# Other start addresses for some SBUF tensors of a hypergraph convolution kernel

## The chip, the cores and the metric

The kernel runs on one core of a Trainium2 chip. The metric is the device time of one launch in microseconds. The kernel before takes 351.95 us (median of 3 runs, 351.78 to 352.3).

## The reference

For each of 32 graphs with 256 nodes, `x` [256, 256] and `adj` [256, 256] go through two hypergraph convolutions with a ReLU and a layer norm between them, then a residual and a last layer norm:

```
H = (adj != 0);  w = adj's first row
conv(x, W, b) = Dn * (H @ (Be * (H^T @ (x @ W^T)))) + b      # Dn = 1/(H @ w), Be = 1/column sums of H
h = layer_norm(relu(conv(x, W1, b1)), gamma, beta)           # 512 hidden columns
y = conv(h, W2, b2) + x
out = layer_norm(x + y)                                      # no scale and shift
```

All of it is float32; W1 is [512, 256], W2 is [256, 512].

## The kernel before, in words

H · Be · Hᵀ is the same matrix in both convolutions, so the kernel builds A = H Be Hᵀ [256, 256] once for a graph and computes relu((A x) W1ᵀ Dn + b1), then A ((h) W2ᵀ) Dn + b2. Every float32 factor is split into a high part in the reduced format float32r and a low part, the rest (`a_hi`, `a_lo` and so on); a product is three matmuls, hi·hi, hi·lo and lo·hi, added up in PSUM. ScalarE (ACT) makes the high parts, VectorE (DVE) and GpSimd (POOL) the low parts.

Each engine runs its own program over "slots", one for a graph, written by `run` (L279). In slot i, TensorE (PE) does these stages in this order, each a function:

- `hidden` (L410, L415) for graph i: stationary operand `p_hi`/`p_lo`, moving `w1_hi`/`w1_lo`; 24 matmuls of 256 columns.
- `aggregate_y` (L453, L458) for graph i-1: stationary `a_hi`/`a_lo`, moving `y_hi`/`y_lo`; 12.
- `build_a` (L377, L379) for graph i+1: stationary `ht`, moving `hb_hi`/`hb_lo`; 8 (those of L377 have 258 columns).
- `transpose_r` (L424) for graph i: stationary `r` (the ReLU's output), moving `ident`; 8 of 128 columns.
- `aggregate_x` (L392, L397) for graph i+1: stationary `x_hi`/`x_lo`, moving `a_hi`/`a_lo`; 12.
- `project` (L436, L441) for graph i: stationary `r_hi`/`r_lo`, moving `w2_hi`/`w2_lo`; 24.

That makes 88 matmuls in a slot, each with its own load of the stationary operand (LDWEIGHTS, "PEld" in the rows). The load for the next matmul runs beside the current one. The middle slots are loops of hardware (`Fori`), the first and last are written out. The order on the other engines is written by hand too, in their `slot` functions; all DMAs are issued from SyncE (SP).

SBUF tensors are allocated in the order in which `sb` is called, each at the end of the one before, sizes rounded up to 32 bytes in each partition. The first address that is free in each partition is 128 modulo 512. The `fill` tensors are never read or written: they only move what is allocated behind them. A tensor's rows and the slices that one matmul or load reads begin at whole multiples of 512 bytes from its start, so the start modulo 512 is that of every slice. Only the allocations of the first part of the kernel function (from `ident` to `x_lo` and `r`) are touched by the change; no instruction is.

Of the kernel before, what the change touches and what calls it, by code (L numbers as in the profile page):

```python
# [34 lines left out]
F32R = mybir.dt.float32r  # L35
# [3 lines left out]
P = 128  # L39
# [5 lines left out]
def hypergraph_resnorm_kernel(nc, x, adj, W1, b1, gamma, beta, W2, b2, out):  # L45
    N, C, DI = x.shape
    DH = W1.shape[0]
    DO = W2.shape[0]
    CT, ET, DT, HT_, OT = C // P, C // P, DI // P, DH // P, DO // P
# [6 lines left out]
    with ExitStack() as ctx:  # L56
        def sb(name, shape, dt=F32):
            return ctx.enter_context(nc.sbuf_tensor(name, shape, dt))
# [5 lines left out]
            return ctx.enter_context(nc.semaphore(name))  # L64


        ident = sb("ident", [P, P])
        ident_b = sb("ident_b", [P, P], BF16)
        eps = sb("eps", [P, 1])
        fill0 = sb("fill0", [P, 24])  # L70


        w1_hi = sb("w1_hi", [P, DT, DH], F32R)
# [3 lines left out]
        fill32 = sb("fill32", [P, 8])  # L77
        hb_hi = sb("hb_hi", [P, ET, 2 * C], F32R)
        hb_lo = sb("hb_lo", [P, ET, C], F32R)
        y_hi = sb("y_hi", [P, CT, DO], F32R)  # L80
        y_lo = sb("y_lo", [P, CT, DO], F32R)
        fill64 = sb("fill64", [P, 8])
        p_hi = sb("p_hi", [P, DT, C], F32R)
        p_lo = sb("p_lo", [P, DT, C], F32R)
        r_hi = sb("r_hi", [P, HT_, C], F32R)
        r_lo = sb("r_lo", [P, HT_, C], F32R)
        fill96 = sb("fill96", [P, 8])
        a_hi = [sb(f"a_hi{j}", [P, CT, C], F32R) for j in range(2)]
        a_lo = [sb(f"a_lo{j}", [P, CT, C], F32R) for j in range(2)]
        ht = sb("ht", [P, ET, C], F32R)  # L90
        fill160 = sb("fill160", [P, 16])
        x_hi = sb("x_hi", [P, CT, DI], F32R)
        x_lo = sb("x_lo", [P, CT, DI], F32R)
        r = sb("r", [P, CT, DH])
# [992 lines left out]
```

## Time and profile before

| what | value |
| --- | --- |
| median of 3 runs | 351.95 us |
| the profiled execution's own time | 351.89 us |
| its span, first to last instruction | 350.0 us |
| PE busy (matmuls) | 331.5 us, 95% |
| DVE busy | 328.0 us, 94% |
| ACT busy | 247.3 us, 71% |
| POOL busy | 214.6 us, 61% |
| TensorE clock, mean | 0.995 of full speed |

The span is 1.89 us less than the execution's own time. Busy time is the time covered by the engine's instructions; matmuls overlap in it, so a busy PE isn't one at its peak. A matmul's duration in the profile is not its share of time: what one costs is the distance from its start to the next one's start.

### The profile page before, as it was taken

The page shows a single profiled execution, that of the slowest core. Times are in us where ns is not written, and L with a number is a line of the kernel's source. Part 1 is how long each engine was busy: PE and PEld are TensorE (multiplying, and loading weights), DVE is VectorE, ACT ScalarE, POOL GpSimd, SP SyncE. Part 2 cuts the span into 40 slices and gives each one's busy share as a digit, 9 for nine tenths or more (in the row PEclk, how much of TensorE's full clock was granted, in tenths as well). Part 3 has the DMA queues.
Part 4 walks back from the last instruction along what each step waited for, and adds up shares of the span by engine and source line. Part 5 has one row for each costly group of instructions (what it writes and reads, how often), then busy time and mean ns, then how long its engine had stood idle before and what let it go on. Part 6 is the DMA issues. An engine that isn't in the chain of part 4 may idle for free.

```text
span 350.0 us, 10490 instructions
## 1 busy us (share of the span) xinstructions
PE 331.5 (95%) x2844; PEld 328.2 (94%) x2844; DVE 328.0 (94%) x1082; ACT 247.3 (71%) x588; POOL 214.6 (61%) x268
## 2 busy tenths in 40 slices
PE   1889999999999999999999999999999999999972
PEld 1879999999999999999999999999999999999971
DVE  3899999999999999999999999999999999999984
ACT  3476677777777777777778777777777777778644
POOL 3667755566776555577755556776555677755420
PEclk9999999999999999999999999999999999999997
DMA  7732222333331232343222234331232333210002
GB/s 221 187 77 76 63 75 78 88 96 105 105 102 65 85 92 76 104 105 105 76 89 75 87 93 105 105 99 67 88 91 75 105 105 105 75 60 16 32 33 90
DMA packets 31582, 31.27 MB, mean 89 GB/s; under 512 B 17968, under 2 KB 18640, under 8 KB 31568
## 3 DMA queue, kind: packets, MB, share of 16 engines
q1 hardware_dynamic: 31568, 31.11, 31.0%
q8 instruction: 6, 0.10, 0.1%
q14 instruction: 8, 0.07, 0.1%
HBM read 18.78 MB, written 8.39 MB: 78 GB/s over the span
## 4 chain that ended last, share of the span: by engine, by line
PE 90%; DVE 5%; DMA 2%; issue 1%; ACT 1%; SPq 0%; ACTq 0%; DVEq 0%
PE ys L436 16%; PE zr L410 16%; PE qs L453 8%; PE ys L441 8%; PE zr L415 8%; PE ps L392 8%; PE zr L424 7%; PE aps L379 4%; PE aps L377 4%; PE qs L458 4%; PE ps L397 4%; DMA w_in<-in_L_gnn_W_dram 2%; DVE r_lo L659 1%; PE zr L472 1%; DVE w_c L554 1%
## 5 line engine op out<-in xcount | busy, mean ns | idle before, releaser
L994 POOL TENSOR_TENSOR hb_hi<-ht,edge_inv 128x512 fp32r<-128x512 f32 x32 | 33.5, 1046 | 108.7 <-DVE edge_inv L729 108.7
L881 ACT ACTIVATE r<-v 128x512 f32<-128x512 f32 x64 | 40.5, 633 | 44.3 <-DVE v L577 44.3
L410 PE MATMUL zr<-w_hi,p_hi 128*128 128x256 f32 x256 | 64.4, 276 | 0.8 <-ACT p_hi L903 0.8
L410 PE MATMUL zr<-w_lo,p_hi 128*128 128x256 f32 x256 | 64.4, 276 | 0.0
L436 PE MATMUL ys<-w_hi,r_hi 128*128 128x256 f32 x256 | 61.4, 277 | 0.5 <-ACT r_hi L886 0.5
L436 PE MATMUL ys<-w_lo,r_hi 128*128 128x256 f32 x256 | 61.2, 276 | 0.0
L987 POOL TENSOR_TENSOR y_lo<-y,y_hi 128x256 fp32r<-128x256 f32 x64 | 47.4, 759 | 11.6 <-ACT y_hi L875 11.4
L577 DVE SCALAR_TENSOR_TENSOR v<-zr,node_inv,b_all 128x512 f32<-128x512 f32 x64 | 47.7, 745 | 3.3 <-PE zr L415 1.6
L415 PE MATMUL zr<-w_hi,p_lo 128*128 128x256 f32 x256 | 50.1, 277 | 0.0
L436 PEld LDWEIGHTS ys<-w_hi,r_hi 128*128 128x128 f32 x256 | 48.2, 188 | 0.9 <-issue 0.8
L410 PEld LDWEIGHTS zr<-w_hi,p_hi 128*128 128x128 f32 x256 | 48.0, 188 | 0.9 <-issue 0.9
L436 PEld LDWEIGHTS ys<-w_lo,r_hi 128*128 128x128 f32 x256 | 48.1, 188 | 0.0
L410 PEld LDWEIGHTS zr<-w_lo,p_hi 128*128 128x128 f32 x256 | 48.0, 188 | 0.0
L1017 POOL TENSOR_TENSOR x_lo<-x_in,x_hi 128x512 fp32r<-128x512 f32 x32 | 46.9, 1466 | 0.0
L583 DVE BATCH_NORM_STATS2 st<-r 128x6 f32<-128x512 f32 x64 | 43.9, 687 | 3.0
L875 ACT CAST y_hi<-y 128x256 fp32r<-128x256 f32 x64 | 26.0, 407 | 25.2 <-DVE y L678 25.2
L659 DVE TENSOR_TENSOR r_lo<-zr,r_hi 128x512 fp32r<-128x512 f32 x64 | 42.2, 659 | 0.0
L1026 POOL TENSOR_TENSOR res<-x,b_all 128x512 f32<-128x512 f32 x32 | 41.1, 1283 | 0.0
L886 ACT CAST r_hi<-zr 128x512 fp32r<-128x512 f32 x64 | 34.5, 592 | 9.1 <-PE zr L424 9.1
L441 PE MATMUL ys<-w_hi,r_lo 128*128 128x256 f32 x256 | 40.1, 277 | 0.5 <-DVE r_lo L659 0.4
L415 PEld LDWEIGHTS zr<-w_hi,p_lo 128*128 128x128 f32 x256 | 38.5, 188 | 0.1
L707 DVE TENSOR_SCALAR h<-adj_in 128x512 bf16<-128x512 f32 x32 | 33.6, 1050 | 3.5 <-DMA adj_in<-in_adj_dram 3.5
(91 smaller groups left out, 987.8 us busy)
## 6 DMA issues: line engine op xcount, KB each, us to landing
adj_in<-in_adj_dram SPq DMA_DIRECT2D x32, 256.0 KB, 2.8
x_in<-in_x_dram SPq DMA_DIRECT2D x32, 256.0 KB, 2.6
out_dram<-out_sb SPq DMA_DIRECT2D x32, 256.0 KB, 2.0
w_in<-in_L_gnn_W_dram SPq DMA_DIRECT2D x2, 512.0 KB, 6.6
h_cols<-h SPq DMA_TRANSPOSE x30, 2.9
gamma_all<-in_L_gnn_gamma_dram SPq DMA_DIRECT2D x1, 256.0 KB, 7.2
b_all<-in_L_gnn_b_dram SPq DMA_DIRECT2D x1, 256.0 KB, 8.4
beta_all<-in_L_gnn_beta_dram SPq DMA_DIRECT2D x1, 256.0 KB, 8.4
```

Source lines behind the costliest of these rows:

```text
L410: pe.matmul(z_ps[t][:, cols], p_hi[:, k, at], w[:, k, cols], start=(k == 0 and w is w1_hi), stop=False)
L415: ins = pe.matmul(z_ps[t][:, cols], p_lo[:, k, at], w1_hi[:, k, cols], start=False, stop=(k == DT - 1))
L436: pe.matmul(y_ps[t], r_hi[:, k, at], w[:, k, :], start=(k == 0 and w is w2_hi), stop=False)
L441: ins = pe.matmul(y_ps[t], r_lo[:, k, at], w2_hi[:, k, :], start=False, stop=(k == HT_ - 1))
L577: dve.scalar_tensor_tensor(v[:, t, :], z_ps[t][:, :], node_inv[j % 2][:, t:t + 1], b1_all[:, :], ALU.mult, ALU.add).then_inc(v_tile, 1)
L583: dve.bn_stats(st[:, t, :], r[:, t, :]).then_inc(st1_tile, 1)
L659: dve.tensor_tensor(r_lo[:, 2 * k:2 * k + 2, :], r_ps[k], r_hi[:, 2 * k:2 * k + 2, :].bitcast(F32), ALU.subtract).then_inc(r_lo_tile, 1)
L881: act.activation(r[:, t, :], v[:, t, :], ACT.Relu).then_inc(r_tile, 1)
L886: act.copy(r_hi[:, 2 * k:2 * k + 2, :], r_ps[k]).then_inc(r_hi_tile, 1)
L987: pool.tensor_tensor(y_lo[:, t, :], y[:, t, :], y_hi[:, t, :].bitcast(F32), ALU.subtract).then_inc(y_lo_tile, 1)
L1017: pool.tensor_tensor(x_lo[:, :, :], x_in[j % 2][:, :, :], x_hi[:, :, :].bitcast(F32), ALU.subtract).then_inc(x_lo_done, 1)
L1026: pool.tensor_tensor(res[j % 2][:, :, :], x2[:, :, :], b2_all[:, :].unsqueeze(1).broadcast_to([P, CT, DO]), ALU.add).then_inc(res_done, 1)
```

## The change

`ident` moves behind a new filler of 448 bytes, the filler behind `eps` grows by 64 bytes, `y_hi`/`y_lo` move behind `ht`, `ht` moves ahead of them, and two fillers of 64 bytes stand ahead of A and of x. Worked out from the sizes, the start addresses modulo 512 are:

| tensors | role on PE | before | after |
| --- | --- | --- | --- |
| `w1_*`, `w2_*` | moving | 0 | 0 |
| `p_*`, `r_hi`, `r_lo` | stationary | 64 | 64 |
| `hb_*` | moving | 32 | 32 |
| `ht` | stationary | 96 | 96 |
| `y_*` | moving | 32 | 160 |
| `a_*` | moving in `aggregate_x`, stationary in `aggregate_y` | 96 | 224 |
| `x_hi`, `x_lo` | stationary | 160 | 288 |
| `r` | stationary | 160 | 288 |
| `ident` | moving | 128 | 64 |
| `h`, `h_cols`, `x_in`, `adj_in`, `res`, `t_sb`, `out_sb`, `x2`, `v`, `y`, the bias rows, W1 and W2 as loaded | none in the loop | 160 | 288 |

```
+        fill_i = sb("fill_i", [P, 112])
         ident = sb("ident", [P, P])
         ident_b = sb("ident_b", [P, P], BF16)
         eps = sb("eps", [P, 1])
-        fill0 = sb("fill0", [P, 24])
+        fill0 = sb("fill0", [P, 40])
...
         hb_lo = sb("hb_lo", [P, ET, C], F32R)
-        y_hi = sb("y_hi", [P, CT, DO], F32R)
-        y_lo = sb("y_lo", [P, CT, DO], F32R)
         fill64 = sb("fill64", [P, 8])
...
         fill96 = sb("fill96", [P, 8])
+        ht = sb("ht", [P, ET, C], F32R)
+        fill160 = sb("fill160", [P, 16])
+        y_hi = sb("y_hi", [P, CT, DO], F32R)
+        y_lo = sb("y_lo", [P, CT, DO], F32R)
+        fill224 = sb("fill224", [P, 16])
         a_hi = [sb(f"a_hi{j}", [P, CT, C], F32R) for j in range(2)]
         a_lo = [sb(f"a_lo{j}", [P, CT, C], F32R) for j in range(2)]
-        ht = sb("ht", [P, ET, C], F32R)
-        fill160 = sb("fill160", [P, 16])
+        fill288 = sb("fill288", [P, 16])
         x_hi = sb("x_hi", [P, CT, DI], F32R)
```

## Rows read from the trace of the kernel before

**Rows 1.** The page: engine busy time, granted clock by slice, shares of the ending chain.

```profile
PE 331.5 (95%) x2844; PEld 328.2 (94%) x2844; DVE 328.0 (94%) x1082; ACT 247.3 (71%) x588; POOL 214.6 (61%) x268
...
PEclk9999999999999999999999999999999999999997
...
PE 90%; DVE 5%; DMA 2%; issue 1%; ACT 1%; SPq 0%; ACTq 0%; DVEq 0%
```

**Rows 2.** Busy time by window; then PEclk, DMA share, GB/s: two slots.

```profile
100.00:110.09 10.09, 10.09 (x91) 10.09 (x89) 9.93 (x35) 7.60 (x19) 6.53 (x9) 1.00 0.29 87
110.09:120.18 10.09, 10.09 (x90) 10.09 (x89) 9.80 (x35) 7.52 (x19) 6.54 (x9) 1.00 0.32 93
```

**Rows 3.** Timeline of PE, first matmul of each stage of one slot (start, us).

```profile
179.61 0.28 PE L410 MATMUL zr<-w_hi,p_hi 128*128 128x256 f32 x1
...
182.33 0.28 PE L453 MATMUL qs<-y_hi,a_hi 128*128 128x256 f32 x1
...
183.75 0.28 PE L377 MATMUL aps<-hb_hi,ht 128*128 128x258 f32 x1
...
184.69 1.04 PE L424 MATMUL zr<-ident,r 128*128 128x128 f32 x8
...
185.69 0.28 PE L392 MATMUL ps<-a_hi,x_lo 128*128 128x256 f32 x1
...
186.98 0.28 PE L436 MATMUL ys<-w_hi,r_hi 128*128 128x256 f32 x1
...
189.70 0.28 PE L410 MATMUL zr<-w_hi,p_hi 128*128 128x256 f32 x1
```

**Rows 4.** Groups of PE, `aggregate_x`, mean ns of one: window 34.85:35.5, then 186.25:186.9.

```profile
L392 PE MATMUL ps<-a_hi,x_lo 128*128 128x256 f32 x2 | 0.5, 276 | 0.0
...
L392 PE MATMUL ps<-a_hi,x_lo 128*128 128x256 f32 x2 | 0.5, 281 | 0.0
```

**Rows 5.** Groups of PE, `project`: window 187:187.85, then 336.9:337.7.

```profile
L436 PE MATMUL ys<-w_lo,r_hi 128*128 128x256 f32 x4 | 1.0, 276 | 0.0
...
L436 PE MATMUL ys<-w_lo,r_hi 128*128 128x256 f32 x4 | 1.0, 281 | 0.0
```

**Rows 6.** Timeline of PE, `project` of the first slot, three of its matmuls.

```profile
35.57 0.28 PE L436 MATMUL ys<-w_hi,r_hi 128*128 128x256 f32 x1
...
36.04 0.28 PE L436 MATMUL ys<-w_hi,r_hi 128*128 128x256 f32 x1
...
36.26 0.28 PE L436 MATMUL ys<-w_hi,r_hi 128*128 128x256 f32 x1
```

**Rows 7.** Timeline of DVE and PE: `p_lo` and the matmul that reads it.

```profile
189.26 0.68 DVE L749 TENSOR_TENSOR p_lo<-ps,p_hi 128x512 fp32r<-128x512 f32 x1
...
190.16 0.39 PE L415 MATMUL zr<-w_hi,p_lo 128*128 128x256 f32 x2
```

**Rows 8.** Groups of POOL and ACT, whole run, mean ns of one.

```profile
L1017 POOL TENSOR_TENSOR x_lo<-x_in,x_hi 128x512 fp32r<-128x512 f32 x32 | 46.9, 1466 | 0.0
L1026 POOL TENSOR_TENSOR res<-x,b_all 128x512 f32<-128x512 f32 x32 | 41.1, 1283 | 0.0
...
L881 ACT ACTIVATE r<-v 128x512 f32<-128x512 f32 x64 | 40.5, 633 | 44.3 <-DVE v L577 44.3
...
L920 ACT ACTIVATE x<-x_in 128x512 f32<-128x512 f32 x32 | 20.2, 632 | 0.0
```

**Rows 9.** Timeline of POOL: `x_lo` of the slot of rows 3.

```profile
182.72 1.48 POOL L1017 TENSOR_TENSOR x_lo<-x_in,x_hi 128x512 fp32r<-128x512 f32 x1
```

## The prediction, made blind

> **What bounds the kernel now.** I read the page's busy line first, then the chain that ended last, then one slot at a time. PE is busy 331.5 of 350.0 us and the chain is PE for 90% [rows 1]; DVE with 94% looks as full, so the question is which of them waits. The windows of two neighbouring slots answer it: in 10.09 us PE is busy all 10.09, its clock is granted in full (1.00, the 2.4 GHz level), DVE is busy 9.93 and 9.80, ACT 7.5 to 7.6, POOL 6.5 [rows 2]. So in the loop PE never waits, and DVE has 0.16 to 0.29 us to spare in a slot. A change moves the time if it moves the distance between matmul starts, or if it makes another engine late by more than its cover.
>
> The starts in one slot give the price of each stage [rows 3]:
>
> - `hidden`: 24 matmuls in 182.33 - 179.61 = 2.72 us, 113 ns each.
> - `aggregate_y`: 12 in 1.42 us, 118 ns each.
> - `build_a`: 8 in 0.94 us, 118 ns each.
> - `transpose_r` and the first of `aggregate_x`: 9 in 1.00 us. If that one costs 118, the eight transposes are 110 ns each, though of 128 columns only.
> - the other 11 of `aggregate_x`: 1.29 us, 117 ns each.
> - `project`: 24 in 2.72 us, 113 ns each.
>
> The sum is 10.09 us, the slot's length. So there are two pitches for matmuls of one shape, 113 and 118 ns. A group's mean duration shows them too: 276 ns goes with the first and 281 ns with the second [rows 4, 5]. The pair that runs at 113 in the loop has its moving operand at 0 and its stationary one at 64 modulo 512; those at 118 are (32, 96) in `aggregate_y` and `build_a`, and (96, 160) in `aggregate_x`. The difference is 64 in all, so the difference between the operands alone doesn't explain the two.
>
> Nor does the pair alone. In the first slot four matmuls of `aggregate_x` ran with 276 ns, and the same ones in the loop with 281 [rows 4]; and in the last slot `project` ran with 281 after a wait, where the loop has 276 [rows 5]. Each of the two pairs can thus run in either rhythm. What the addresses may set is which one a stage enters and whether it stays.
>
> **The change, part by part.** It adds and removes no instruction, no wait and no DMA; queues and order stay. Its cost is what the moved addresses do to PE's pitch and to the durations of the others.
>
> *Matmuls of `aggregate_y` and `aggregate_x` (24 in a slot).* (32, 96) becomes (160, 224), and (96, 160) becomes (224, 288). Both keep the difference of 64, and every one of these addresses moves by exactly 128. Modulo 32, 64 and 128 nothing changes for them. The only split of addresses that the rows show is between 0 and 64 on one side and odd multiples of 32 (32, 96, 160) on the other; the new addresses are odd multiples of 32 again. I take 0. If they went to 113, the slot would gain 12 x 5 + 11 x 4 = 0.10 us; the other end, another step of the same size upwards, is 0.10 us lost.
>
> *Where stages meet.* The load for a stage's first matmul runs beside the last one of the stage before. `hidden` to `aggregate_y` was (0, 96) and becomes (0, 224); `aggregate_x` to `project` was (96, 64) and becomes (224, 64); `aggregate_y` to `build_a` was (32, 96) and becomes (160, 96); `build_a` to the transposes was (32, 160) and becomes (32, 288). Each difference is the same as before modulo 128. Here the rhythm changes over, so here lies the risk. I take 0. The nearest rows for a worse entry are the first slot's `project`: its first four matmuls took 36.04 - 35.57 = 0.47 us where four at 113 take 0.45, and the next two 0.22 [rows 6], so 0.02 us lost; the far end is that `project` stays at 118 throughout, 24 x 5 = 0.12 us in a slot, and `hidden` behind it the same again.
>
> *Transposes.* `ident` and `r` are the only pair whose difference changes modulo 128, from 32 to 224. They cost 110 ns each now, the least of all, for half the columns. I take 0, since below 110 no row of PE in the loop lies. The other end is the 118 of the 256-column matmuls: 8 x 8 = 0.06 us in a slot.
>
> The Trainium skill (TensorE: Matmul & The Clock Gate, Part 2, step 1) says that PE has two independent SBUF read ports, so that loading the next weights doesn't take read bandwidth from the running matmul. By it no address would matter and the change is worth exactly 0; the rows with 113 and 118 ns for one shape fit that only if the two rhythms have another cause than the addresses. It leans towards no change, and I don't lean on it alone.
>
> *The other engines.* The tensors behind `x_lo` all move together from 160 to 288, so they keep their places to each other, and `ht` to `hb`, and `p`, `r_hi` and `r_lo` stay where they are. ACT takes 633 ns to read and write 128x512 at 160 (`r` from `v`) and 632 for `x2` [rows 8], no sign of a sensitive address. POOL is uneven: 1466 ns for `x_lo` and 1283 for `res`, one shape [rows 8]; both have all operands at one place modulo 512 before and after. I take 0. Where it could hurt: `p_lo` is ready at 189.94 and PE reads it at 190.16, a cover of 0.22 us [rows 7]; `x_lo` is ready at 184.20 for 185.5, 1.3 us [rows 3, 9]. Were DVE's work in a slot 0.3 us longer, DVE would set the slot; below that its slack hides it.
>
> **The sum.** 0 + 0 + 0 + 0 for each of about 31 slots, against the profiled execution's own time of 351.89 us (its span of 350.0 and 1.89 around it); the median of the runs is 351.95, 0.06 more, so the forecast is 351.9 us.
>
> **The rivals.**
>
> *A, faster: a 118 stage falls to 113.* For it speaks that `aggregate_x` has been at 276 ns with the old addresses [rows 4], so little may be needed to tip it, and that `hidden` hands over to `aggregate_y` at another distance than before. Against it: the same residues modulo 128. Both stages: 0.10 x 31 = 3.1 us, 348.8. Only `aggregate_x` (0.04) gives 350.7 and only `aggregate_y` (0.06) 350.0. If `build_a` came too (8 x 5 = 0.04) it would be 4.3 us, 347.6; DVE's slack of 0.16 to 0.29 us [rows 2] still just covers that slot of 9.95.
>
> *B, slower: `project` keeps the slow rhythm.* Its place is the load of `r_hi` beside the last matmul of `aggregate_x`; the distance goes from -32 to -160. It decides from the point where the rhythm isn't shed within the first matmuls. For it speaks the last slot, where eight matmuls in a row stayed at 281 [rows 5]. Price: 24 x 5 x 31 = 3.7 us, 355.6; with `hidden` too 359.3. If it is shed late, as in the first slot [rows 6], 0.02 x 31 = 0.6 us, 352.5, which is still within what I call the same.
>
> *C, slower: the transposes lose their pitch* with the identity at 64 and `r` at 288: at 118 it is 0.06 x 31 = 2.0 us, 353.9; half of that, 352.9. For it: this is the one pair that changes modulo 128. Against it: they have the fewest bytes to stream, and 128 against 160 cost them nothing although 160 is an odd multiple of 32.
>
> *D: an operand of DVE or POOL gets slower* and `p_lo` comes late by more than 0.22 us: some 0.1 us a slot beyond the cover, 3 us, 355.
>
> **How the numbers follow.** A measurement of this kernel can tell about 0.2%, 0.7 us, from no change. No change within that: 0.47, the late shedding included. A: 0.29, split evenly between one stage and both. B: 0.10. C: 0.10. D: 0.04. That gives 0.29 faster, 0.47 the same, 0.24 slower. The range is 348.6 to 354.6 us: it takes in A with both stages and C in full, and leaves out A with `build_a` and the full B and D, together under 0.2. The likeliest case alone is 351.3 to 352.6.
>
> **What would show it.** If I am right, a slot is still 10.09 us, the groups of L453, L458, L392 and L397 keep a mean of 281 ns (L392 with `x_hi` its 301, which holds the first after the transposes), those of L410 and L436 keep 276, and the stage starts of a slot have the distances above. A shows as 276 in L453 or L392 and a shorter slot; B as 281 in L436; C as over 1.00 us between the first transpose and the second matmul of `aggregate_x`; D as idle time of PE in the loop. The prediction is wrong if address bits above 128 matter to PE, for which the rows before have no case.

## The result, and the profile after

The changed kernel takes 356.45 us (median of 5 runs, 355.32 to 357.76) against 351.95 before: a ratio of 1.0114, 95% interval 1.009 to 1.0138 (the two medians alone give 1.0128). It is slower by 4.5 us, outside the range of the prediction. A run over 1.5% above the fastest of its own kernel is in the slow state and left out of every median below, which is one run of `yax_only` (361.38 us). The profiled execution took 356.18 us, its span is 354.4.

One slot on PE, from the timeline of the changed kernel (start and duration in us; its lines are numbered 3 higher), the first matmul of each stage:

```profile
99.46 0.28 PE L413 MATMUL zr<-w_hi,p_hi 128*128 128x256 f32 x1
...
102.29 0.28 PE L456 MATMUL qs<-y_hi,a_hi 128*128 128x256 f32 x1
...
103.65 0.28 PE L380 MATMUL aps<-hb_hi,ht 128*128 128x258 f32 x1
...
104.59 1.04 PE L427 MATMUL zr<-ident,r 128*128 128x128 f32 x8
...
105.59 0.28 PE L395 MATMUL ps<-a_hi,x_lo 128*128 128x256 f32 x1
...
106.85 0.28 PE L439 MATMUL ys<-w_hi,r_hi 128*128 128x256 f32 x1
...
109.68 0.28 PE L413 MATMUL zr<-w_hi,p_hi 128*128 128x256 f32 x1
```

Beside [rows 3], the two rhythms have changed places. `hidden` takes 102.29 - 99.46 = 2.83 us instead of 2.72, `project` 109.68 - 106.85 = 2.83 instead of 2.72. `aggregate_y` takes 1.36 instead of 1.42, and the 11 matmuls of `aggregate_x` 1.26 instead of 1.29. `build_a` and the transposes stay (0.94 and 1.00). A slot is 10.22 us by these rounded starts, 10.21 by the exact ones, instead of 10.09. The group means say the same, over the whole run (mean ns is the number ahead of the second bar):

```profile
L413 PE MATMUL zr<-w_lo,p_hi 128*128 128x256 f32 x256 | 66.0, 281 | 0.0
L439 PE MATMUL ys<-w_lo,r_hi 128*128 128x256 f32 x256 | 63.2, 281 | 0.0
...
L456 PE MATMUL qs<-y_hi,a_lo 128*128 128x256 f32 x128 | 32.2, 276 | 0.0
```

`w1` with `p` and `w2` with `r_hi`, whose addresses modulo 512 did not move, have the mean of 281 ns now; `y` with A has 276. The window of a slot (busy time of PE, its loads, DVE, ACT, POOL, each with its count; then clock, DMA share and GB/s) shows that PE still waits for nobody and has its full clock, as in [rows 2]:

```profile
100.00:110.21 10.21, 10.21 (x90) 10.21 (x90) 9.95 (x34) 7.60 (x18) 6.48 (x9) 1.00 0.34 90
```

One slot of the 30 whole ones, from 262.88 us on, took 11.12 us, 0.91 more. In its window PE's loads are busy 10.37 of 11.12, so here PE does wait:

```profile
262.88:274.00 11.12, 11.06 (x91) 10.37 (x89) 10.84 (x34) 7.40 (x18) 6.38 (x9) 1.00 0.29 83
```

The timelines of DVE and POOL at its start say why:

```profile
263.08 0.48 DVE L681 SCALAR_TENSOR_TENSOR y<-ys,rstd,beta_w 128x256 f32<-128x256 f32 x1
263.48 0.72 DVE L647 SCALAR_TENSOR_TENSOR shift<-mv,rstd 128x2 f32<-128x2 f32 x1
...
264.86 1.05 DVE L722 TENSOR_SCALAR hb_hi<-edge_w 128x4 fp32r x1
...
263.45 1.43 POOL L990 TENSOR_TENSOR y_lo<-y,y_hi 128x256 fp32r<-128x256 f32 x2
264.84 1.04 POOL L1012 TENSOR_TENSOR hb_lo<-ht,edge_inv_lo 128x512 fp32r<-128x512 f32 x1
```

`shift` writes two columns and needs 0.15 us alone; here it starts 0.03 us behind the first of POOL's two `y_lo` and ends 0.02 us behind its end. The copy of the edge weights, four columns, starts 0.02 us behind `hb_lo` and ends 0.03 us behind its end. The two holds cost DVE 1.5 us, more than its slack, and the slot is 0.91 us longer. Most slots of the changed kernel have one such hold, of 0.55 us, and keep their 10.21 us. From 69 us on these three small instructions (`shift`, `node_inv`, the copy) are held 26 times in this profile, and each time the end comes 0.02 to 0.03 us behind that of a POOL instruction. In the profiles of the changed kernel, of `yax_only` and of `y64` below, nine slots take 11.1 us, and they are just those in which the copy takes 1.05 us.

The sum over the profiled spans, 354.4 against 350.0: the 30 whole slots took 307.2 us instead of 302.8, which is 4.4 (28 of them 0.12 longer, 3.4; the first 0.03; one 1.03). What lies ahead of them and behind cancels.

### The profile page after: what moved, and what is told of

Same layout as the page of the kernel before. It is cut to its first block, busy times and chain, and to the rows that moved or that the text cites. A ratio compares the mean times of both kernels' runs of the same rounds, so it can differ in the third digit from the quotient of the medians.

```text
span 354.4 us, 10490 instructions
## 1 busy us (share of the span) xinstructions
PE 337.6 (95%) x2844; PEld 333.2 (94%) x2844; DVE 329.7 (93%) x1082; ACT 247.6 (70%) x588; POOL 213.9 (60%) x268
## 4 chain that ended last, share of the span: by engine, by line
PE 91%; DVE 5%; ACT 1%; issue 1%; DMA 1%; ACTq 0%; DVEq 0%
PE ys L439 16%; PE zr L413 16%; PE ys L444 9%; PE ps L395 8%; PE zr L418 8%; PE qs L456 8%; PE zr L427 7%; PE aps L380 4%; PE aps L382 4%; PE ps L400 4%; PE qs L461 4%; DMA adj_in<-in_adj_dram 1%; DVE r_lo L662 1%; DVE hb_lo L745 0%; DVE v L580 0%
## 5 line engine op out<-in xcount | busy, mean ns | idle before, releaser
L997 POOL TENSOR_TENSOR hb_hi<-ht,edge_inv 128x512 fp32r<-128x512 f32 x32 | 33.3, 1041 | 113.3 <-DVE edge_inv L732 113.3
L413 PE MATMUL zr<-w_hi,p_hi 128*128 128x256 f32 x256 | 66.2, 281 | 0.8 <-ACT p_hi L906 0.8
L413 PE MATMUL zr<-w_lo,p_hi 128*128 128x256 f32 x256 | 66.0, 281 | 0.0
L439 PE MATMUL ys<-w_hi,r_hi 128*128 128x256 f32 x256 | 63.3, 282 | 0.5 <-ACT r_hi L889 0.5
L439 PE MATMUL ys<-w_lo,r_hi 128*128 128x256 f32 x256 | 63.2, 281 | 0.0
L990 POOL TENSOR_TENSOR y_lo<-y,y_hi 128x256 fp32r<-128x256 f32 x64 | 46.4, 742 | 12.2 <-ACT y_hi L878 12.0
L418 PE MATMUL zr<-w_hi,p_lo 128*128 128x256 f32 x256 | 51.1, 281 | 0.0
L1020 POOL TENSOR_TENSOR x_lo<-x_in,x_hi 128x512 fp32r<-128x512 f32 x32 | 46.7, 1461 | 0.0
L444 PE MATMUL ys<-w_hi,r_lo 128*128 128x256 f32 x256 | 41.2, 282 | 0.6 <-DVE r_lo L662 0.6
L912 ACT ACTIVATE out_sb<-t_sb,shift,rstd 128x256 f32<-128x256 f32 x64 | 34.9, 593 | 3.7 <-DVE shift L647 3.7
```

Source lines behind the costliest of these rows:

```text
L413: pe.matmul(z_ps[t][:, cols], p_hi[:, k, at], w[:, k, cols], start=(k == 0 and w is w1_hi), stop=False)
L418: ins = pe.matmul(z_ps[t][:, cols], p_lo[:, k, at], w1_hi[:, k, cols], start=False, stop=(k == DT - 1))
L439: pe.matmul(y_ps[t], r_hi[:, k, at], w[:, k, :], start=(k == 0 and w is w2_hi), stop=False)
L444: ins = pe.matmul(y_ps[t], r_lo[:, k, at], w2_hi[:, k, :], start=False, stop=(k == HT_ - 1))
L912: act.activation(out_sb[j % 2][:, t, :], t_sb[j % 2][:, t, :], ACT.Identity, bias=shift[:, t:t + 1], scale=rstd[:, CT + t:CT + t + 1]).the ...
L990: pool.tensor_tensor(y_lo[:, t, :], y[:, t, :], y_hi[:, t, :].bitcast(F32), ALU.subtract).then_inc(y_lo_tile, 1)
```

## The experiments

Each ratio is to runs of the kernel before made beside it (medians of 351.8 to 352.2 us); "rhythm" is the pitch of 256-column matmuls, fast 113.3 ns and slow 117.8 ns.

### One cause or the other, in the kernel

Three kernels undo parts. `shift512` is the kernel before with a longer filler:

```
-        fill0 = sb("fill0", [P, 24])
+        fill0 = sb("fill0", [P, 24 + 128])
```

> The kernel before with the filler ahead of the weights 512 bytes longer: every start modulo 512 is as before, modulo 1024 all (but the identity's) move by 512, as they do in the changed kernel. Theory P with the period 1024: hidden and project rise from 113 to 118 ns a matmul, 48 x 4.5 = 0.21 us in a slot, up to 6.7 us in all, unless aggregate_y and aggregate_x fall, which would leave it near 355.5. Theory R, with all that counts within 512 bytes: 10.09 us a slot and 351.9 us, no difference.

352.36 us (10 runs, ratio 1.0008, interval 0.9987 to 1.0028), the slots of the profile 10.09 us but for four of 10.11 to 10.35. So the address bit for 512 isn't it.

`ident_only` moves the identity alone:

```
+        fill_i = sb("fill_i", [P, 112])
         ident = sb("ident", [P, P])
...
-        fill0 = sb("fill0", [P, 24])
+        fill0 = sb("fill0", [P, 40 + 128])
```

> The kernel before with only the identity moved, from 128 to 64 modulo 512; all other starts keep their place modulo 1024. If the changed kernel's slow rhythm comes in through the transposes (identity against r, and the load of x beside the last transpose), hidden and project are at 118 ns here too, aggregate_y and part of aggregate_x at 113, a slot of 10.21 us and 355.5 us or more. If it comes from the new places of y, A, x and r, this kernel is as before, 10.09 us and 351.9 us.

352.44 us (10 runs, ratio 1.001, 0.9988 to 1.0032), slots of 10.09 and 10.11 in turn. Rival C falls: the transposes keep 109 ns. The 0.014 us of every second slot are in `project`, 0.2 us in all, too little for the median to show.

`yax_only` is the changed kernel with the identity back at 128:

```
-        fill_i = sb("fill_i", [P, 112])
...
-        fill0 = sb("fill0", [P, 40])
+        fill0 = sb("fill0", [P, 24])
```

> The other part of the change alone: y at 160, A at 224, x and r at 288 modulo 512, the identity still at 128 and the weights at 0 modulo 1024. If this part carries the loss, a slot is 10.21 us with hidden and project at 118 ns and aggregate_y at 113, 355.5 us or more; if the identity or the shift by 512 bytes carries it, 10.09 us and 351.9 us.

359.05 us (median of 3 runs, 355.57 to 360.75; ratio 1.014, 1.0067 to 1.0212). Slots of 10.23 us, `hidden` and `project` slow, `aggregate_y` fast, and four slots of 11.1 in its profile, which is of the run of 360.75 us (3.6 us for the four). The loss is in the new places of y, A, x and r.

### TensorE alone: pairs of addresses

`pairs` has two tiles of 8 KB, one for the moving and one for the stationary operand, both starting at 0 modulo 1024, and takes slices at chosen bytes:

```
a = m // 4 + (j % 2) * 1024
b = s // 4 + (j // 2 % 4) * 128
pe.matmul(ps[i % 4][:, 0:256], stat[:, b:b + 128], mov[:, a:a + 256], start=True, stop=True)
```

> This kernel computes nothing of the reference: it copies part of x to the output and runs 272 groups of 20 matmuls (256 columns, float32r, stationary operand 128x128) on TensorE, with a short wait ahead of each group and no work on the other engines beside a tiny activation. Groups 0 to 255 take every moving start m in 0, 32, ..., 480 (modulo 512; modulo 1024 it is the same number) with every stationary start m + d, d in 0, 32, ..., 480; groups 256 to 271 take m + 512 with d = 64. Theory P (each pair of starts has a pitch of its own): the group means fall into classes that depend on (m, d) alone; (0, 64) then gives 113 ns, (32, 96) and (96, 160) give 118, (160, 224) gives 113; and if the start modulo 1024 is what made the first pair slow after the change, (512, 64) gives 118 in the last groups. Theory R (a rhythm that is carried from one stage to the next and switched where the stages meet): every group that begins after a wait settles in the same way, whatever its pair, mostly at 118 or after four to six matmuls at 113, and the last 16 groups are as the first ones.

Worked out from the starts in the trace, the mean of the last 9 pitches of a group, as the median over all moving starts (31 or 32 groups for each distance; the one group that ran at the lower clock is left out):

| stationary minus moving, modulo 256 | 0 | 32 | 64 | 96 | 128 | 160 | 192 | 224 |
| --- | --- | --- | --- | --- | --- | --- | --- | --- |
| ns for a matmul | 120.0 | 118.8 | 113.3 | 118.9 | 118.8 | 120.3 | 117.8 | 117.0 |

Distances above 256 repeat those below to 0.3 ns for all but eight of 127 pairs of groups. The moving start itself hardly matters: of 32 groups at 64, 31 end at 113.3, whether it is 0, 32 or 480. Seven of the eight have the moving start at 64 and the stationary one less than 256 bytes ahead; there the distance of 64 ended at 117.8 and that of 192 at 113.3. Why is not known; in `meets` below stages with starts of 64 and 128 reached 113 ns too. Group means of the profile show it, for (0, 64), (160, 224) and (0, 96):

```profile
L107 PE MATMUL ps<-mov,stat 128*128 128x256 f32 x12 | 1.5, 276 | 0.0
...
L107 PE MATMUL ps<-mov,stat 128*128 128x256 f32 x12 | 1.6, 281 | 0.0
```

(the first line is the answer for both of the first two). So a distance of 64 is the one at which 113 ns is usual; of the 223 groups at other distances one got there. But it doesn't force it: one of these groups stayed at 117.8, as did three of the last 16, and most began slow and fell after three to six matmuls (one went 124, 118, 113, 114 ns). Theory P is right on the distance and wrong on the rest: (32, 96) and (96, 160) can be as fast as (0, 64), and start 512 matters only in that three groups stayed slow.

### TensorE alone: the kernel's own sequence

`chain` keeps the order of the 88 matmuls and transposes of a slot and only sets the starts:

```
for _ in range(SLOTS):
    hidden(c)
    aggregate_y(c)
    build_a(c)
    transpose_r(c)
    aggregate_x(c)
    ins = project(c)
```

> TensorE alone: the kernel computes nothing of the reference (it copies part of x to the output), and runs the 88 matmuls and transposes of a slot in the kernel's order, three slots for each of 20 sets of start addresses, with no other engine at work beside a tiny activation between sets. Sets 0 to 3 have the starts of the kernel before, of the changed one, of its tensors with the identity at 128, and of the kernel before with the identity at 64. Theory R (the rhythm is TensorE's own and is switched where stages meet): by the third slot set 0 has hidden and project at 113 ns and aggregate_y and aggregate_x at 118, sets 1 and 2 the reverse, set 3 is as set 0. Rival O (another engine's accesses switch it): all four sets look alike here, because nothing else runs. Sets 4 to 16 move y, A, x and r together in steps of 32; under theory R some of them have more fast stages than set 0, and which is decided by the meeting distances modulo 256. Sets 17 and 18 move r alone, set 19 puts hb at 160 and ht at 224 beside y and A.

Mean pitch in the third slot by stage, in ns, without each stage's first two pitches, and the length of the second slot:

| starts of y, A, x, r, identity | `hidden` | `aggregate_y` | `aggregate_x` | `project` | slot, us |
| --- | --- | --- | --- | --- | --- |
| before: 32, 96, 160, 160, 128 | 113.3 | 117.8 | 117.8 | 113.3 | 10.11 |
| changed: 160, 224, 288, 288, 64 | 117.8 | 113.3 | 114.0 | 117.8 | 10.21 |
| changed, identity 128 | 117.8 | 113.3 | 114.1 | 117.8 | 10.23 |
| before, identity 64 | 113.3 | 117.8 | 117.8 | 113.3 | 10.11 |
| changed with r at 160, identity 128 | 113.3 | 113.8 | 118.0 | 113.6 | 10.07 |
| before with r at 288 | 113.3 | 117.8 | 114.1 | 113.5 | 10.07 |
| 96, 160, 224, 224, 128 | 113.3 | 113.3 | 113.3 | 113.3 | 10.03 |
| 64, 128, 192, 192, 128 | 117.8 | 117.8 | 117.8 | 117.8 | 10.30 |

The first two lines repeat the real kernels' slots (10.09 and 10.21) to 0.02 us with no other engine at work, so rival O falls: the rhythm is PE's own. (The DMAs to the output are over at 27 us, where the second slot of the first line begins.) With the starts of before, `r` at 288 makes `aggregate_x` fast and costs nothing; it only hurts together with the new places of the others. The group means of the profile for `hidden` (second slot) of the first and of the second line:

```profile
L127 PE MATMUL ps<-mov,stat 128*128 128x256 f32 x23 | 2.8, 276 | 0.0
...
L127 PE MATMUL ps<-mov,stat 128*128 128x256 f32 x23 | 2.9, 281 | 0.0
```

`chain2` is the same program with other starts and, in three of its sets, 256 columns in `build_a`:

> TensorE alone again, 20 more sets of starts, nothing of the reference computed. Set 0 is y 96, A 160, x and r 224, identity 128: 10.01 us in the second slot. Sets 1 to 7 move hb and ht together: under theory R build_a stays near 117 ns in all, since its matmuls of 258 columns break the rhythm, and the stages behind it change with the meeting distances. Set 8 is set 0 with 256 columns in build_a: 113 ns there, a slot of 9.98 us. Sets 9 to 14 move r alone: the transposes stay at 109 ns in all, and what changes is the rhythm of the stages behind them. Set 15 is the kernel before with 256 columns: as before, build_a at 118.

The first set took 10.01 us. `build_a` stayed between 116.8 and 119.6 ns in all sets with 258 columns. With 256 columns and hb and ht where they are it stayed slow too (117.8), which I had put at 113; only with hb at 96 and ht at 160 did it run at 113.2, for a slot of 9.98 us. The same starts with 258 columns gave the longest slot of all, 10.32 us, with every 256-column stage slow. So the two extra columns are not the only thing that keeps it slow: y at 96 meets ht at 96, a distance of 0. The kernel before with 256 columns in `build_a` differs from what I expected too: `aggregate_x` falls to 114.1 ns and the slot is 10.07 us.

### Undoing one start in the changed kernel

```
+        fill_r = sb("fill_r", [P, 96])
         r = sb("r", [P, CT, DH])
+        fill_h = sb("fill_h", [P, 32])
```

> The changed kernel with one start put back: r, which only the eight transposes read on TensorE, at 160 modulo 512 instead of 288 (two fillers keep everything behind it). Theory R (the rhythm is carried from stage to stage and switched where they meet): with r at 288 the first load of r runs 256 bytes from hb, 0 modulo 256, beside the last matmul of build_a, and that and the next meetings let aggregate_x fall into the fast rhythm, from which the meeting of A and r_hi puts project and hidden into the slow one. With r at 160 hidden, project and aggregate_y go at 113 to 114 ns and aggregate_x stays at 118, a slot is 10.07 us, the time is 351.6 us (351.2 to 352.2). Theory P (a stage's own two addresses decide): no matmul of hidden or project reads r, so they stay at 118, a slot of 10.21 us and 355.3 us or more.

351.5 us (10 runs; ratio 0.9985, 0.9962 to 1.0007), slots of 10.07 us from the third whole one on: the whole loss is gone. The groups of PE from 100 to 200 us, `hidden`, `project` and `aggregate_x`:

```profile
L415 PE MATMUL zr<-w_lo,p_hi 128*128 128x256 f32 x80 | 20.1, 276 | 0.0
...
L441 PE MATMUL ys<-w_lo,r_hi 128*128 128x256 f32 x78 | 18.8, 277 | 0.0
...
L397 PE MATMUL ps<-a_hi,x_lo 128*128 128x256 f32 x40 | 10.3, 281 | 0.0
```

No matmul of `hidden` or `project` reads `r`, and their own addresses are those of the changed kernel, yet moving `r` by 128 bytes brings them back. Theory R stands; a pair's own addresses don't decide. `chain` says the same without the other engines (its lines of the changed starts with r at 288 and at 160, identity 128).

### What a meeting does

`meets` walks through 360 stages, each with the stationary start 64 behind the moving one, the next stage a random multiple of 32 bytes further on:

> TensorE alone, nothing of the reference computed: six walks of 60 stages with 14 matmuls each and no wait inside a walk. Each stage has its stationary operand 64 bytes behind its moving one, and the next stage begins 0, 32, ..., 224 bytes further on, in random order, so that the load for its first matmul runs at 64, 96, ..., 288 bytes (64 to 224, 0 and 32 modulo 256) from the last moving operand. Theory R: the rhythm behind a meeting (113 or 118 ns) follows from the rhythm ahead of it and this distance modulo 256, whatever the addresses themselves: a distance of 64 is no meeting at all and keeps either rhythm; 160 keeps the fast one (the kernel with y at 96); 96 turns fast to slow in hidden to aggregate_y of the kernel before; 224 turns slow to fast. Rival: no such table exists, and one distance gives both outcomes from the same rhythm about equally often.

The distance is the stationary start of the new stage minus the moving start of the old one, modulo 256. Outcome of all 354 meetings, judged by the last four pitches of the new stage, as cases that end fast of all cases (one of those at 128 from slow came from the lower clock):

| distance | 0 | 32 | 64 | 96 | 128 | 160 | 192 | 224 |
| --- | --- | --- | --- | --- | --- | --- | --- | --- |
| from fast | 0 of 23 | 0 of 20 | 26 of 26 | 0 of 20 | 0 of 21 | 26 of 26 | 0 of 23 | 27 of 27 |
| from slow | 21 of 21 | 20 of 22 | 0 of 20 | 16 of 21 | 13 of 24 | 14 of 18 | 4 of 22 | 20 of 20 |

From the fast rhythm the table is strict; from the slow one it is not, except at 0, 64 and 224. The same three meetings between stages of 256 columns in `chain` and `chain2` (`hidden` to `aggregate_y`, `aggregate_x` to `project`, `project` to `hidden`) came to one of the strict cases 271 times, and each time as the table has it. Every stage of `meets` has its own distance of 64, so both operands jump by the same amount where stages meet; that it is the one load beside the old matmul that switches the rhythm, and not the jump, isn't shown. Group means of the profile ahead of and behind one meeting at 96 and one at 224:

```profile
L106 PE MATMUL ps<-mov,stat 128*128 128x256 f32 x15 | 1.9, 277 | 0.0
...
L106 PE MATMUL ps<-mov,stat 128*128 128x256 f32 x14 | 1.8, 281 | 0.0
...
L106 PE MATMUL ps<-mov,stat 128*128 128x256 f32 x10 | 1.3, 276 | 0.0
```

(fast, then slow behind the distance of 96; slow again ahead of 224, the same line, then fast behind it). The kernels' own meetings can be read off:

| meeting | before | changed | changed, r at 160 | y at 96 | y at 64 |
| --- | --- | --- | --- | --- | --- |
| `hidden` to `aggregate_y` | 96 | 224 | 224 | 160 | 128 |
| `aggregate_y` to `build_a` | 64 | 192 | 192 | 0 | 32 |
| `build_a` to transposes | 128 | 0 | 128 | 192 | 160 |
| `aggregate_x` to `project` | 224 | 96 | 96 | 160 | 192 |
| `project` to `hidden` | 64 | 64 | 64 | 64 | 64 |

Before: `aggregate_x` is slow, 224 makes `project` fast, 64 keeps `hidden` fast, 96 makes `aggregate_y` slow. Changed: `aggregate_x` turns fast in its first matmuls, and from fast, 96 always gives slow; 64 keeps that through `hidden`, 224 makes `aggregate_y` fast. With `r` back, `aggregate_x` stays slow, and from slow, 96 mostly gives fast.

### Two kernels from the table

`y96` has y at 96, A at 160, x and r at 224 and the identity at 128. Against `yax_only`:

```
         ht = sb("ht", [P, ET, C], F32R)
-        fill160 = sb("fill160", [P, 16])
         y_hi = sb("y_hi", [P, CT, DO], F32R)
```

> The kernel before with y at 96, A at 160, x and r at 224 modulo 512 (the difference of 64 in each pair is kept) and the identity at 128. TensorE alone ran this set with every stage but build_a at 113 ns, 10.01 us a slot. Theory R, if the other engines keep up: 10.01 us a slot, 31 x 0.08 = 2.5 us less than before, 349.4 us. Rival: VectorE, which had 0.16 to 0.29 us to spare in a slot of 10.09, or its collisions with GpSimd eat part of it: 350 to 352 us, with some slots over 10.5.

349.51 us (8 runs, 348.92 to 353.09; ratio to before 0.994, 0.9904 to 0.9976): faster than both kernels, by 2.3 us than the one before beside it (351.81). Slots of 10.01 and 10.03 us; in the window of one, DVE is busy 9.85 of 10.01, so it kept up:

```profile
100.00:110.01 10.01, 10.01 (x91) 10.01 (x90) 9.85 (x34) 7.60 (x19) 6.48 (x9) 1.00 0.28 87
```

`y64` has y at 64, A at 128, x and r at 192. Against `yax_only`:

```
-        fill160 = sb("fill160", [P, 16])
+        fill160 = sb("fill160", [P, 120])
```

> The kernel before with y at 64, A at 128, x and r at 192 modulo 512 and the identity at 128: the same difference of 64 in every pair. By the table of meetings that TensorE alone gave, hidden to aggregate_y meets at 128 (from fast always slow, from slow either), aggregate_y to build_a at 32, aggregate_x to project at 192 (from fast always slow, from slow mostly slow), project to hidden at 64 (keeps), so the slow rhythm holds everywhere; TensorE alone took 10.30 us a slot with these starts. Theory R: 10.30 us a slot, 31 x 0.21 = 6.5 us more than before, 358.3 us, and more where VectorE runs into GpSimd. Rival (the other engines help the rhythm back, or the table doesn't carry over): under 355 us.

359.2 us (5 runs; ratio 1.0196, 1.016 to 1.0231), slots of 10.30 us and four of 11.12 in its profile. The groups from 100 to 200 us are slow in each stage, here `hidden`, `project`, `aggregate_y`:

```profile
L412 PE MATMUL zr<-w_lo,p_hi 128*128 128x256 f32 x80 | 20.7, 281 | 0.0
...
L438 PE MATMUL ys<-w_lo,r_hi 128*128 128x256 f32 x76 | 18.8, 281 | 0.0
...
L455 PE MATMUL qs<-y_hi,a_lo 128*128 128x256 f32 x40 | 10.3, 281 | 0.0
```

### The long slots

`after_edge_act` moves the copy of the edge weights from DVE to ACT, where it stands at the start of the slot:

```
-                if known(m, j + 1) and i != -1:
-                    edge_weight(m, j + 1)
...
+            def edge_weight(m, j):
+                wait(act, A_tile, tiles(m, j - 1, 1))
...
+                act.copy(hb_hi[:, :, C:C + 2], w.bitcast(F32)).then_inc(edge_w_done, 1)
```

> The changed kernel with one tiny instruction moved: the copy of the edge weights into hb (128x4) goes from VectorE to ScalarE. Theory L (lock): in the changed kernel the copy and the shift or node_inv ahead of it run into a GpSimd instruction and wait for its end, and when both do, VectorE is over 1 us late and the slot takes 11.12 us instead of 10.21. With the copy on ScalarE only the first collision can happen, no slot is over 10.3 us, the time is that of the 10.21 us slots alone, 355.3 us, and the spread of the runs (355.32 to 357.76) shrinks to under 0.7 us. Rival: the long slot is a hiccup of something else (a fetch, a DMA), and the time and the spread stay, 356.4 us and 2.4 us. Hidden and project stay at 118 ns under both.

356.22 us (4 runs, 355.03 to 357.87; ratio 1.0121). The profile has no slot of 11.1, but one of 10.38, and its second slot begins at 28.81 us instead of 28.07. So the long slot went as theory L has it; the time and the spread didn't, and the stretch ahead of the second slot differs by as much among the profiles here (27.8 to 29.5 us, each of another kernel). Inconclusive on the time: 356.22 against 356.45 us can't be told apart.

`after_ylo2` makes POOL's instruction short instead:

```
+                e = DO if number(m, j) == 0 else 2
-                pool.tensor_tensor(y_lo[:, t, :], y[:, t, :], y_hi[:, t, :].bitcast(F32),
+                pool.tensor_tensor(y_lo[:, t, 0:e], y[:, t, 0:e], y_hi[:, t, 0:e].bitcast(F32),
```

> The changed kernel, but GpSimd's y_lo subtraction covers 2 of 256 columns from the second graph on, so that its instruction is short; the low part of y is stale elsewhere. Theory L (VectorE's shift, node_inv or edge-weight copy is held until the GpSimd instruction beside it has ended): shift and node_inv keep 0.15 us in every slot, no slot takes over 10.3 us, and the time is 355.3 us. Rival (the long slot comes from elsewhere): slots of 11.1 us still occur, and the time stays at 356.4 us. TensorE's rhythm, 118 ns in hidden and project, stays under both.

360.11 us (4 runs, 358.75 to 360.97; ratio 1.0223): slower than the changed kernel, which neither theory said. `shift` and `node_inv` keep their 0.15 us in the loop, as theory L says. But POOL now reaches `hb_lo` earlier, and the edge-weight copy runs into it in every second slot. From the timeline of DVE:

```profile
70.14 0.15 DVE L647 SCALAR_TENSOR_TENSOR shift<-mv,rstd 128x2 f32<-128x2 f32 x1
70.21 0.16 DVE L701 SCALAR_TENSOR_TENSOR node_inv<-node_w,node_r 128x2 f32<-128x2 f32 x1
...
70.95 1.01 DVE L722 TENSOR_SCALAR hb_hi<-edge_w 128x4 fp32r x1
```

Those slots take 10.45 to 10.53 us, which theory L had put at 10.3 at most. The hold follows POOL's timing, not one instruction of it.

## Why the prediction was wrong

**What bounds the kernel.** Right: PE's pitch, with two rhythms, which neither the pair nor its difference fixes. Each rhythm was in the rows [rows 4, 5], and carrying over is what the runs showed.

**"Modulo 32, 64 and 128 nothing changes for them" and "I take 0".** This is the step that failed, and the same step under "Where stages meet". I took a residue modulo 128 for enough because no row of before held a case above it. The period is 256, and the meetings moved by 128: 96 to 224, 224 to 96, 64 to 192, 128 to 0. I should have kept the meetings apart from the pairs: the pairs' distances, all 64, were the same modulo anything, the meetings' were not. What the runs showed in place of the 0: `project` and `hidden` went to 117.8 ns (0.107 and 0.103 us a slot lost), `aggregate_y` to 113.3 and `aggregate_x` most of the way (0.053 and 0.032 gained), 0.12 us a slot in all. With no row for the new distances, the 0.47 on "no change" had nothing under it but my choice of 128.

**The size of rival B** was right: I priced `project` slow at 0.12 us a slot with `hidden` the same again; measured are 0.107 and 0.103. Rival A came at the same time: `aggregate_y` gained 0.053 (0.06 forecast), `aggregate_x` 0.032 (0.04). I had set A and B against each other as cases of opposite sign, when both are outcomes of one cause and can come together. Their sum is 0.12 us a slot, 3.5 us.

**The mechanism of rival B** was wrong in part. I placed it at the load of `r_hi` beside the last matmul of `aggregate_x`, which is where the rhythm turns. But that meeting, at 96, gives fast from slow in most cases. What made it give slow is that `aggregate_x` comes in fast, and that is due to `r` at 288, read in the stage ahead of it: with `r` at 160 it comes in slow, and `project` turns fast.

**Transposes and identity** (C): 0 for their own pitch, right (109.0 and 109.3 ns). The term looked at the cost of the transposes alone; what they hand on to `aggregate_x` it left out, and the loss came that way. **Other engines** (D): the durations didn't move with the addresses, right (`x_lo` 1461 ns for 1466, `r` 633 for 633 [rows 8]). But their timing against each other did. `node_inv` or `shift` is held for 0.55 us in nearly every slot of the changed kernel (mean of `node_inv` 483 ns, 178 before), and now and then a second hold follows and costs 0.91 us. That the length of the slot brings this about isn't shown: with slots of 10.07 us (`after_r160`) `node_inv` is held in every second one. I had the price of a late DVE, but looked for the cause in addresses. The cover of 0.22 us for `p_lo` was misread as well: `p_lo` is the stationary operand, and its load starts at 190.05, 0.11 us behind 189.94.

The Trainium skill (SBUF — State Buffer, Who interferes with whom) says that a VectorE instruction with two SBUF inputs contends with a GpSimd instruction that reads SBUF, that one in a two-port mode contends with GpSimd as well, and that the one that began first shuts the other out until it has ended. The trace agrees: `shift`, with two inputs, 0.72 us and the copy 1.05, each until the GpSimd instruction that began 0.02 to 0.03 us ahead had ended. That the copy, with one input, runs in a two-port mode no run here shows. The rule that I weighed from the Trainium skill (TensorE: Matmul & The Clock Gate, Part 2, step 1), two independent read ports of PE, held only in part: loads and matmuls do run side by side, but with no other compute engine at work a matmul took from 113.3 to 120.3 ns depending on the distance of their addresses. The measurement decides here.

**Settled and open.** Settled: 3.5 us of the loss are PE's rhythm, it turns where stages meet and by distances modulo 256, and among the changed starts `r` at 288 is the one whose undoing takes the loss away. Open: what in the memory or in PE makes the two rhythms, why some meetings from the slow rhythm go either way, and how the transposes pass the rhythm on, for which no table was made. How much the long slots add to the median isn't settled either; the profiled execution had one, and the fastest of the five, 355.32 us, is close to what the rhythm alone gives (351.95 and 3.5).

## What to carry to other kernels

When a kernel is bound by back-to-back float32r matmuls with their own loads, look at the pitch stage by stage, not at the mean, and list two distances modulo 256: the stationary start minus the moving start within a stage (64 was the good one here), and the new stage's stationary start minus the old stage's moving start where stages meet (64, 160 and 224 kept the fast rhythm). Then run the bare sequence of matmuls with candidate addresses: it gave the slot of the real kernel to 0.02 us in all six cases that both had. A residue for which the trace has no case is an unknown, however many smaller residues agree.

## What the runs showed of the hardware

- A 128x256 float32r matmul with its own 128x128 load has a pitch of 113.3 ns at best at the full clock; distances other than 64 modulo 256 cost 3.7 to 7 ns by their medians, with one group of 223 as an exception (`pairs`).
- At a distance of 64 two rhythms are stable, 113.3 and 117.8 ns, and hold over the 48 matmuls of `project` and `hidden`; a meeting at another distance can switch them (`meets`: from fast, 0 of 107 stayed fast at 0, 32, 96, 128 or 192).
- A two-column instruction of DVE took 0.15 us alone and up to 0.73 us (in the loop of the changed kernel) behind a POOL instruction, a four-column copy up to 1.05 us.
